# A vision-transformer layer with routed experts: the seven chunks after attention are interleaved more finely, three buffers become five, and GpSimd waits for each four output scatters

## Chip, core and metric

One core of one Trainium2 chip runs the whole layer. The metric is the device time of one execution in microseconds (us). Three runs of the kernel before gave 1163.05 to 1164.26 us, with a median of 1163.65 us.

## What is computed

32 images of 1024 patches become tokens of 64 numbers. Each image goes through single-head attention, a residual sum and a layer norm. Then a mixture of 8 experts follows: each token goes to the one expert with the largest gate probability, and an expert takes at most 5120 tokens.

```
h = tok(x)                                   # (32, 1024, 64)
h = layernorm(h + attention(h))
idx = argmax(softmax(h @ gate_w + gate_b))   # one expert of 8 for each token
pos = place of the token among those of its expert
y = relu(h @ w1[idx] + b1[idx]) @ w2[idx] + b2[idx]
y = nan_to_num(y * prob * (pos < 5120))
out = layernorm(h + y)
```

## The kernel before, in words

There are two kinds of work. **Attention** goes image by image: `run_windows` calls `step(b, ...)` for b from -2 to 33 on every engine, and step b holds the scores of image b with pieces of its neighbours. Two steps after an image's scores, GpSimd (`scatter`, L1279) writes its 1024 normed rows into a DRAM buffer `slots`, sorted by expert, with eight indirect DMAs of 128 rows each. **Experts** go by chunks. A chunk is four units of 256 rows of `slots`, each with its expert's weights. There are NC = 34 chunks. Chunks 0 to 26 are hosted by the steps 6 to 32, one each; `INSIDE` = 27 is the first that isn't. Chunks 27 to 33 come after the last step, in each engine's `rounds`. A table that VectorE makes says which rows and which expert a unit has; chunks 27 and 28 go by the table of image 30, and chunks 29 to 33 (`LAST` = 29) by that of image 31, the last one, so they need its rows in `slots`.

A chunk c passes through these pieces, each a small function of its engine:

- SyncE, `load_chunk` (L405): waits for the table, reads eight numbers of it, waits until the images' rows are in `slots` and until the buffer that chunk c - NBUF used is free (its `b_u_ready` and `b_yT_ready`), and issues twelve DMAs. `NBUF` (L78) is 3.
- ScalarE `rows_beside`, TensorE `rows_turn` and ScalarE `xT_copy`: the rows are turned. TensorE `up` (twice), ScalarE `rectify` (twice), TensorE `down`, ScalarE `sums_copy`: the two matrix products. TensorE `turn_back`: the result is turned back.
- VectorE `weigh`, `finite`, `to_numbers`, `residual_sum`, `centre`; ScalarE `squares`; VectorE `sum_of_squares`; ScalarE `deviation`; VectorE `scaled`: the second layer norm, which ends in one of `NOUT` = 4 output buffers `b_o`. `residual_sum(c)` waits until the scatters of chunk c - 4 have landed.
- GpSimd `spread_out` (L1289): eight indirect DMAs (L1297), each of 128 rows of 64 floats, put the chunk into `out` at its tokens' places. They count on the semaphore `b_scattered[c % 4]`, 16 for each DMA.

The order after the steps is set by the list that `run_windows` (L354) makes: 27, 28, None, None, 29 to 33, None, None. Each round has a chunk c, the chunk `back` one place before it and the chunk `done` two places before. The two None in the middle let chunk 28 go through its last pieces before an engine comes to chunk 29. Within a round TensorE has `rows_turn(c)`, `turn_back(back)`, `up`, `up`, `down`.

On GpSimd's queue (`step`, L1301) a step that hosts a chunk and has a full image (b up to 31) scatters image b - 2 to `slots`, does the residual and the norm of image b - 1, and lays eight `spread_out` DMAs of chunk `chunk_of(b - 2)` around `norm_rows`. In step 32 there is no `spread_out`; chunk 24 gets its own at the end of step 33, behind the eight scatters of image 31. Chunks 25 to 33 are then spread out in `rounds`, with nothing between the eight DMAs of one chunk and of the next but the wait for `b_o_ready`.

Of the kernel before, what the change touches and what calls it, by code (L numbers as in the profile page):

```python
# [16 lines left out]
NB = 32  # L17
# [4 lines left out]
NT = S // P  # L22
# [32 lines left out]
NC = (NB * S // UNIT + E) // 4  # L55

HOST = [*range(6, NB + 1)]
INSIDE = len(HOST)
# [16 lines left out]
UNITS = sum(TAKEN)  # L75
LEFT = max(TAKEN)
LAST = IMAGE.index(NB - 1)
NBUF = 3  # L78
NOUT = 4
WIDE = (P, P, 1, E, E, NT, E, E * E, LEFT, E, E + 1)  # L80
DEEP = (KTOK, D, D, D, E, 1, KA)
# [2 lines left out]
def build(nc, x, posT, wqk, wide, deep, w1, w2, out):  # L84
    slots = nc.dram_tensor("slots", (SLOTS, ROW), F32, kind="Internal").ap()
    with ExitStack() as ctx:
# [209 lines left out]
        exp_done = sem("exp_done")  # L296
# [50 lines left out]
        def run_windows(step, rounds):  # L347

            for b in range(-2, NB + 2):
                step(b, b % 6, lambda k: (b + k) // 3, lambda k: 0 <= b + k < NB)
            order = [chunk_of(NB - 1), chunk_of(NB), *range(INSIDE, LAST), None, None, *range(LAST, NC), None, None]  # L354
            rounds(zip(order[2:], order[1:], order))

        def chunk_of(b):

            return HOST.index(b) if b in HOST else None
# [24 lines left out]
        def _(sp):  # L384
# [73 lines left out]
                if has(3) and has(1) and not has(0):  # L458
                    load_patches(b + 3, 1 - par)

            def rounds(alone):
                for c in range(INSIDE, NC):
                    load_chunk(c)
            run_windows(step, rounds)
# [7 lines left out]
        def _(pe):  # L472
# [125 lines left out]
            def turn_back(c):  # L598
                place = back_place(c)
                pe.wait_ge(b_yT_ready, c + 1)  # L600
                if c >= 1:
                    pe.wait_ge(b_p_ready, c)
                for j in range(CT):
                    last = pe.transpose(place[:, j * P:(j + 1) * P], b_yT[:, j // UT, j % UT * P:(j % UT + 1) * P], c_id[:, :])
                last.then_inc(b_back_done, 1)
# [96 lines left out]
                        if k == 7:  # L702
                            weighted_sum(b, par, 2)

            def rounds(alone):
                for c, back, _ in alone:
                    if c is not None:
                        rows_turn(c)
                    if back is not None:
                        if back == INSIDE - 1:  # L710
                            pe.wait_ge(exp_done, NT * NB)
                        turn_back(back)
                    if c is not None:
                        up(c, 0)
                        up(c, 1)
                        down(c)
            run_windows(step, rounds)


        @block.scalar  # L720
        def _(act):
# [130 lines left out]
                if back is not None and b <= NB:  # L852
                    squares(back)

            def rounds(alone):
                for c, back, done in alone:
                    if done is not None:
                        deviation(done)
                    if c is not None:
                        rows_beside(c)  # L860
                        xT_copy(c)
                        rectify(c, 0)
                        rectify(c, 1)
                        sums_copy(c)
                    if back is not None:
                        squares(back)
            run_windows(step, rounds)


# [3 lines left out]
        def _(dve):  # L873
# [344 lines left out]
                    unit_experts(b - 2)  # L1218
                    unit_places(b - 2)

            def rounds(alone):
                for c, back, done in alone:
                    if done is not None:
                        sum_of_squares(done)
                    if back is not None:
                        weigh(back)
                        finite(back)
                    if done is not None:
                        scaled(done)
                    if back is not None:  # L1230
                        to_numbers(back)
                        residual_sum(back)
                        centre(back)
            run_windows(step, rounds)


        @block.gpsimd
        def _(pool):

            pool.memset(free[:, :, :], 0.0).then_inc(pool_set, 1)  # L1240
            pool.wait_ge(pool_set, 1)
            pool.memset(free[:, :, D + 1:ROW], FAR).then_inc(pool_set, 1)
            pool.wait_ge(w_loaded, 16 * NW)
            pool.wait_ge(const_set, 2)
            for p in range(2):

                pool.tensor_scalar(rows[:, p, :, D + 1], c_tok[:, :], float((p - 2) * S), None, ALU.add)\
                    .then_inc(pool_set, 1)
            pool.wait_ge(pool_set, 4)

            PS = 2

            def residual(n, p):
                wait_apart(pool, t_ready, n + 1)
                wait_apart(pool, v_ready, 2 * n + 2)
                wait_apart(pool, oh_ready, n)
                wait_apart(pool, sq_ready, n)
                pool.tensor_tensor(uc[:, :, :], tt[:, :, :], hh[:, p, :, 0:CG], ALU.add)\  # L1258
                    .then_inc(uc_ready, 1)

            def counted(n, i, ins):
                ins.then_inc(pool_step, 1)
                wait_apart(pool, pool_step, PS * n + i)

            def norm_root(n):

                wait_apart(pool, vs_ready, n + 1)
                counted(n, 1, pool.tensor_scalar(ve[:, :], vs[:, :], 1.0 / D, EPS, ALU.mult, ALU.add))
                pool.tensor_tensor(rstd[:, :], ve[:, :], c_half[:, :], ALU.pow).then_inc(rstd_ready, 1)

            def norm_rows(n, p):
                pool.wait_ge(rstd_ready, n + 1)
                if n >= 2:
                    pool.wait_ge(scattered[p], of_parity(n - 2, p, 16 * NT))
                pool.tensor_tensor(rows[:, p, :, 0:D], uc[:, :, 0:D], per_token(rstd[:, :], D), ALU.mult)
                counted(n, 2, pool.tensor_scalar(rows[:, p, :, D + 1], rows[:, p, :, D + 1], float(2 * S), None,
                                                 ALU.add))

            def scatter(n, p, tiles):  # L1279
                if 0 in tiles:  # L1280
                    wait_apart(pool, prob_ready, n + 1)
                    wait_apart(pool, tail_g, GS * n + GS)
                    wait_apart(pool, pool_step, PS * n + 2)
                for j in tiles:
                    pool.indirect_dma_start(slots, bass.IndirectOffsetOnAxis(ap=idx[:, p, j:j + 1], axis=0),  # L1285
                                            rows[:, p, j, :], None, bounds_check=SLOTS - 1,
                                            oob_is_err=False).then_inc(scattered[p], 16)

            def spread_out(c, tiles=range(NT)):  # L1289
                o = c % NOUT  # L1290
                pool.wait_ge(b_o_ready, c + 1)
                if c == LAST and 0 in tiles:

                    for i in range(NOUT):
                        pool.wait_ge(b_scattered[i], 16 * NT * len(range(i, LAST, NOUT)))
                for j in tiles:
                    pool.indirect_dma_start(out_rows, bass.IndirectOffsetOnAxis(ap=b_ix[:, o, j:j + 1], axis=0),  # L1297
                                            b_o[:, o, j, :], None, bounds_check=T - 1,
                                            oob_is_err=False).then_inc(b_scattered[o], 16)

            def step(b, c, third, has):  # L1301
                par = c % 2

                full = has(0)
                done = chunk_of(b - 2) if full else chunk_of(NB - 2) if b == NB + 1 else None
                if full and done is not None:

                    scatter(b - 2, par, range(4))
                    residual(b - 1, 1 - par)
                    scatter(b - 2, par, range(4, NT))  # L1310
                    norm_root(b - 1)
                    spread_out(done, range(5))
                    norm_rows(b - 1, 1 - par)
                    spread_out(done, range(5, NT))
                    return
                if has(-2):
                    scatter(b - 2, par, range(6 if full else 4))
                if has(-1):
                    residual(b - 1, 1 - par)
                if has(-2):  # L1320
                    scatter(b - 2, par, range(6, NT) if full else range(4, 6))
                if has(-1):
                    norm_root(b - 1)
                    norm_rows(b - 1, 1 - par)
                if has(-2) and not full:
                    scatter(b - 2, par, range(6, NT))
                if done is not None:
                    spread_out(done)

            def rounds(alone):  # L1330
                for c, back, done in alone:
                    if done is not None:
                        spread_out(done)
            run_windows(step, rounds)


# [62 lines left out]
```

## Time and profile before

| | us |
|---|---|
| median of three runs | 1163.65 |
| the profiled execution's own time | 1164.44 |
| span of its trace (first to last instruction) | 1162.6 |
| GpSimd busy, of the span | 697.0 |
| TensorE busy, of the span | 1025.5 |
| start of the first L1297 scatter behind the last scatter to `slots` | 1037.59 |
| start of the last L1297 scatter | 1154.17 |

The trace shows one execution on the core's engines: PE is TensorE's matmul, PEld its weight load, DVE is VectorE, ACT ScalarE, POOL GpSimd and SP SyncE. A q behind an engine (POOLq, SPq) is its sequencer, which issues DMAs and waits. Times are counted from the span's start. The span is 1.8 us shorter than the time of the same execution. In a timeline a row has start, length, engine, line, operation and tiles, and in brackets how long the engine had been idle before it and what ended that. A wait that the profile cannot put down to a releaser is called "issue".

### The profile page before, as it was taken

Reading aid. Unit: us, or ns where it says so; the run is one execution under the profiler, and the core shown is the slowest. Engines: PE = TensorE matmul, PEld = TensorE weight load, DVE = VectorE, ACT = ScalarE, POOL = GpSimd, SP = SyncE. Lnnn points to the kernel's source line nnn. Section 1 sums busy time; section 2 is a strip of 40 time slices with the busy share of each in tenths; the row PEclk is TensorE's granted clock in tenths of the full one; section 3 lists DMA queues with packets and bytes.
Section 4 is the critical chain, followed back from the end, with each engine's and each line's share of the span. In section 5 each row is a group of like instructions: output and inputs, shape, how many; then the busy total and the mean of one; then the engine's idle time right before and its main releaser. Section 6 shows DMA issues by size and latency. Waiting matters only on the chain.

```text
span 1162.6 us, 19281 instructions
## 1 busy us (share of the span) xinstructions
PE 1025.5 (88%) x5534; PEld 582.7 (50%) x5534; DVE 909.4 (78%) x1917; ACT 690.2 (59%) x1072; POOL 697.0 (60%) x696
## 2 busy tenths in 40 slices
PE   3799999999999999999999999999999999744650
PEld 2455555555555555555555555555555554423330
DVE  4657787789898888889898989898888887665451
ACT  2255545666767766676767676766767666543430
POOL 0014444447767676766766667767676776767565
PEclk9999999999999999999999999999999999866775
DMA  4423334444434353544434344434353412024210
GB/s 119 104 69 99 94 88 107 105 105 112 116 85 119 93 132 87 127 102 111 110 97 105 102 115 103 122 84 121 91 133 83 119 53 72 20 75 107 60 31 9
DMA packets 87696, 110.02 MB, mean 95 GB/s; under 512 B 18908, under 2 KB 63919, under 8 KB 87590
## 3 DMA queue, kind: packets, MB, share of 16 engines
q1 hardware_dynamic: 70694, 91.67, 32.9%
q0 software_dynamic: 16896, 17.12, 4.8%
q8 instruction: 45, 0.74, 0.3%
q14 instruction: 61, 0.50, 0.1%
HBM read 40.69 MB, written 18.17 MB: 51 GB/s over the span
## 4 chain that ended last, share of the span: by engine, by line
PE 58%; DVE 27%; issue 7%; ACT 3%; SPq 2%; POOL 1%; DMA 1%; POOLq 0%; DVEq 0%; ACTq 0%
PE p_u L564 15%; DVE mx L951 9%; PE p_st L548 9%; PE p_st L551 7%; PE p_sm L534 5%; PE p_misc L499 4%; PE p_misc L520 4%; PE p_misc L627 3%; PE p_misc L579 3%; PE p_misc L643 2%; DVE ld L1002 2%; POOL out L1297 1%; PE p_sm L643 1%; ACT xh L740 1%; DVE tt L978 1%
## 5 line engine op out<-in xcount | busy, mean ns | idle before, releaser
L1285 POOL DMA_INDIRECT slots<-rows,idx x256 | 261.9, 1023 | 219.8 <-issue 151.0
L951 DVE TENSOR_REDUCE mx<-p_sm 128x1 f32<-128x1024 f32 x252 | 307.2, 1219 | 79.0 <-PE p_sm L534 78.8
L757 ACT ACTIVATE pT<-p_st 128x1024 f32<-128x1024 f32 x256 | 262.0, 1024 | 162.7 <-PE p_st L551 161.3
L1297 POOL DMA_INDIRECT out<-b_o,b_ix x272 | 286.5, 1053 | 103.8 <-issue 72.3
L564 PE MATMUL p_u<-pT,vv 128*64 128x512 f32 x1024 | 262.9, 613 | 0.0
L548 PE MATMUL p_st<-mQ,sK 128*128 128x512 f32 x512 | 184.0, 441 | 5.4 <-ACT pT L757 3.5
L551 PE MATMUL p_st<-mR,sR 72*128 72x512 f32 x512 | 161.8, 397 | 0.0
L534 PE MATMUL p_sm<-sK,mQ 64*128 64x512 f32 x252 | 130.5, 518 | 13.7 <-DVE mx L951 10.0
L548 PEld LDWEIGHTS p_st<-mQ,sK 128*128 128x128 f32 x512 | 79.5, 189 | 103.7 <-issue 85.4
L534 PE MATMUL p_sm<-hi,mQ 64*128 64x512 f32 x252 | 130.4, 517 | 0.0
L798 ACT ACTIVATE b_h<-p_misc,b_w 128x256 f32<-128x256 f32 x244 | 95.6, 474 | 24.2 <-PE p_misc L627 19.6
L551 PEld LDWEIGHTS p_st<-mR,sR 72*128 72x128 f32 x512 | 97.3, 190 | 22.8
L564 PEld LDWEIGHTS p_u<-pT,vv 128*64 128x64 f32 x1024 | 56.5, 135 | 96.2 <-issue 78.7
L534 PEld LDWEIGHTS p_sm<-sK,mQ 64*128 64x128 f32 x252 | 46.8, 186 | 95.2 <-issue 56.6
L735 ACT ACTIVATE hi<-p_misc 128x1024 fp32r<-128x1024 f32 x32 | 32.8, 1024 | 100.0 <-PE p_misc L499 100.0
L1258 POOL TENSOR_TENSOR uc<-tt,hh 128x576 f32<-128x576 f32 x32 | 42.1, 1316 | 77.3 <-DVE tt L978 76.3
L627 PE MATMUL p_misc<-b_xT,b_w 64*128 64x256 f32 x488 | 77.2, 439 | 3.6 <-ACT b_h L798 1.7
L520 PE MATMUL p_misc<-w_px,xt 114*128 114x137 f32 x512 | 78.8, 298 | 0.0
L520 PEld LDWEIGHTS p_misc<-w_px,xt 114*128 114x128 f32 x512 | 65.6, 194 | 15.9 <-issue 15.9
L579 PEld LDWEIGHTS p_misc<-w_j,uu 128*128 128x128 f32 x512 | 62.0, 192 | 5.0 <-ACT uu L762 2.4
L579 PE MATMUL p_misc<-w_j,uu 128*128 128x73 f32 x512 | 61.1, 272 | 1.1 <-ACT uu L762 1.1
L627 PEld LDWEIGHTS p_misc<-b_xT,b_w 64*128 64x128 f32 x488 | 46.6, 206 | 29.5 <-issue 19.0
(184 smaller groups left out, 1527.2 us busy)
## 6 DMA issues: line engine op xcount, KB each, us to landing
mQ<-hi SPq DMA_DIRECT2D x64, 256.0 KB
b_in<-slots SPq DMA_DIRECT2D x136, 66.0 KB
b_w<-in_w SPq DMA_DIRECT2D x136, 65.0 KB
b_w<-in_w SPq DMA_DIRECT2D x136, 64.2 KB
sK<-hi SPq DMA_DIRECT2D x32, 256.0 KB
sK<-lo SPq DMA_DIRECT2D x32, 256.0 KB
mR<-lo SPq DMA_DIRECT2D x32, 256.0 KB, 4.2
sR<-hi SPq DMA_DIRECT2D x32, 256.0 KB, 4.9
```

Of the source, the lines that this page charges most:

```text
L520: last = pe.matmul(p_misc[:, j // 2, (j % 2) * GP:(j % 2 + 1) * GP], xt[0:KTOK, p, t * P:(t + 1) * P], w_px[:, :], start=True, stop=True)
L534: last = pe.matmul(max_place(n, j)[:, a, :], mQ[t][h, j * P:(j + 1) * P], keys[h, a * HALF:(a + 1) * HALF], start=True, stop=True)
L548: pe.matmul(p_st[:, a, :], sK[t][:, k * P:(k + 1) * P], mQ[t][:, a * HALF:(a + 1) * HALF], start=True, stop=False)
L551: last = pe.matmul(p_st[:, a, :], sR[p][0:D + NT, k * P:(k + 1) * P], mR[p][0:D + NT, a * HALF:(a + 1) * HALF], start=False, stop=True)
L564: last = pe.matmul(p_u[c:c + D, a, :], vv[:, p, k, :], pT[k % 4][:, a * HALF:(a + 1) * HALF], start=(r == 0), stop=(r == 3))
L579: last = pe.matmul(p_misc[:, j // 4, (j % 4) * GT:(j % 4 + 1) * GT], uu[:, j * P:(j + 1) * P], w_j[:, :], start=True, stop=True)
L627: pe.matmul(place[:, u, v * UNIT:(v + 1) * UNIT], b_w1[h, r, v, f * P:(f + 1) * P], b_xT[h, v, :], start=True, stop=True).then_inc(b_h_don ...
L757: act.activation(pT[k % 4][:, :], flat(p_st), ACT.Exp).then_inc(exp_done, 1)
L798: act.activation(b_h[:, f, u, v, :], place[:, u, v * UNIT:(v + 1) * UNIT], ACT.Relu, bias=b_w2[:, r, v, u, HB * D + f:HB * D + f + 1]).the ...
L951: dve.tensor_reduce(mx[:, p, j:j + 1], flat(max_place(n, j)), AX.X, ALU.max).then_inc(max_done, 1)
L1285: pool.indirect_dma_start(slots, bass.IndirectOffsetOnAxis(ap=idx[:, p, j:j + 1], axis=0), rows[:, p, j, :], None, bounds_check=SLOTS - 1, ...
L1297: pool.indirect_dma_start(out_rows, bass.IndirectOffsetOnAxis(ap=b_ix[:, o, j:j + 1], axis=0), b_o[:, o, j, :], None, bounds_check=T - 1, ...
```

## The change

`NBUF` becomes 5. The list of rounds goes, and each engine has its own loop over the chunks after attention. TensorE does `up(c, 0)`, `turn_back(c - 1)`, `up(c, 1)`, then turns the rows of chunk c + 1, then `down(c)`. ScalarE and VectorE are interleaved to match; no engine lets chunk 28 run out before chunk 29. On GpSimd step 32 now takes the same path as the steps before it, so that chunk 24 is spread out there (five DMAs ahead of `norm_rows` of image 31, three behind it), and all eight scatters of image 30 go ahead of `norm_root`. `spread_apart` takes the place of `spread_out` for chunks 25 to 33: after each four scatters GpSimd waits until they have landed.

```diff
-NBUF = 3
+NBUF = 5
@@ run_windows
-            order = [chunk_of(NB - 1), chunk_of(NB), *range(INSIDE, LAST), None, None, *range(LAST, NC), None, None]
-            rounds(zip(order[2:], order[1:], order))
+            rounds()
@@ TensorE
-            def rounds(alone):
-                for c, back, _ in alone:
...
+            def rounds():
+                rows_turn(INSIDE)
+                for c in range(INSIDE, NC):
+                    up(c, 0)
+                    if c == INSIDE:
+                        pe.wait_ge(exp_done, NT * NB)
+                    turn_back(c - 1)
+                    up(c, 1)
+                    if c + 1 < NC:
+                        rows_turn(c + 1)
+                    down(c)
+                turn_back(NC - 1)
@@ ScalarE
-            def rounds(alone):
-                for c, back, done in alone:
...
+            def rounds():
+                rows_beside(INSIDE)
+                xT_copy(INSIDE)
+                for c in range(INSIDE, NC):
+                    deviation(c - 2)
+                    rectify(c, 0)
+                    if c + 1 < NC:
+                        rows_beside(c + 1)
+                    rectify(c, 1)
+                    if c + 1 < NC:
+                        xT_copy(c + 1)
+                    sums_copy(c)
+                    squares(c - 1)
+                deviation(NC - 2)
+                squares(NC - 1)
+                deviation(NC - 1)
@@ VectorE
-            def rounds(alone):
-                for c, back, done in alone:
...
+            def rounds():
+                for c in range(INSIDE - 1, NC):
+                    sum_of_squares(c - 1)
+                    weigh(c)
+                    finite(c)
+                    scaled(c - 1)
+                    to_numbers(c)
+                    residual_sum(c)
+                    centre(c)
+                sum_of_squares(NC - 1)
+                scaled(NC - 1)
@@ GpSimd
+            def spread_apart(c):
+
+                o = c % NOUT
+                for h in range(2):
+                    spread_out(c, range(h * NT // 2, (h + 1) * NT // 2))
+                    pool.wait_ge(b_scattered[o], 16 * NT * (c // NOUT) + 8 * NT * (h + 1))
+
             def step(b, c, third, has):
...
-                done = chunk_of(b - 2) if full else chunk_of(NB - 2) if b == NB + 1 else None
-                if full and done is not None:
+                done = chunk_of(b - 2) if b <= NB else None
+                if done is not None:
...
-                if done is not None:
-                    spread_out(done)
-
-            def rounds(alone):
-                for c, back, done in alone:
-                    if done is not None:
-                        spread_out(done)
+
+            def rounds():
+                for c in range(INSIDE - 2, NC):
+                    spread_apart(c)
```

## Rows read from the trace of the kernel before

**Rows 1.** The page: engines over the span, and in 40 equal slices.

```profile
PE 1025.5 (88%) x5534; PEld 582.7 (50%) x5534; DVE 909.4 (78%) x1917; ACT 690.2 (59%) x1072; POOL 697.0 (60%) x696
...
POOL 0014444447767676766766667767676776767565
PEclk9999999999999999999999999999999999866775
```

**Rows 2.** Chain that ended last, from 1140 us: start, us, what.

```profile
1154.17 0.97 POOL out L1297
```

**Rows 3.** Groups by line on GpSimd, 1037 to 1163 us: busy, mean ns, idle before.

```profile
L1297 POOL DMA_INDIRECT out<-b_o,b_ix x80 | 81.9, 1024 | 35.9 <-issue 23.7 <-DVE b_o L1157 12.2
```

**Rows 4.** Timeline of TensorE and VectorE at the gap ahead of chunk 29.

```profile
1067.61 1.09 PE L595 MATMUL p_st<-c_wide,b_x 128*128 128x128 f32 x4 [9.38 <-issue]
...
1082.05 0.69 DVE L1106 TENSOR_TENSOR b_p<-p_st,b_in 128x512 f32<-128x512 f32 x1 [14.09 <-PE p_st L604]
```

**Rows 5.** Timeline of GpSimd, steps 32 and 33, with VectorE's last step for chunk 24.

```profile
1012.54 0.99 POOL L1285 DMA_INDIRECT slots<-rows,idx  x1 [0.17 <-issue]
1013.20 0.69 DVE L1157 TENSOR_TENSOR b_o<-b_c,b_rs 128x512 f32<-128x512 f32 x1
...
1015.91 0.30 POOL L1268 TENSOR_SCALAR ve<-vs 128x8 f32<-128x8 f32 x1 [1.10 <-DVE vs L984]
1016.29 1.73 POOL L1269 TENSOR_TENSOR rstd<-ve,c_half 128x8 f32<-128x8 f32 x1
1018.10 1.17 POOL L1275 TENSOR_TENSOR rows<-uc,rstd 128x512 f32<-128x512 f32 x1
1019.33 0.60 POOL L1276 TENSOR_SCALAR rows<-rows 128x8 f32<-128x8 f32 x1
1020.74 1.51 POOL L1285 DMA_INDIRECT slots<-rows,idx  x1 [0.81 <-POOL rows L1276]
...
1027.37 0.97 POOL L1285 DMA_INDIRECT slots<-rows,idx  x1 [3.84 <-issue]
...
1047.86 0.97 POOL L1297 DMA_INDIRECT out<-b_o,b_ix  x1 [0.30 <-issue]
```

**Rows 6.** The out scatters by line, 1035 to 1163 us: landing counted from the issue's start.

```profile
L1297 POOL DMA_INDIRECT out<-b_o,b_ix x80: 969/972/1352, 1037.6 to 1154.2; - x80
...
DMA to landing us min/median/max: 2.1/2.3/2.9
```

**Rows 7.** The slots tile, whole span: landing of its DMAs.

```profile
DMA to landing us min/median/max: 1.7/1.9/3.6
```

**Rows 8.** Timeline of VectorE and GpSimd around one stall, and GpSimd's widest ordinary gap.

```profile
1007.54 0.96 POOL L1285 DMA_INDIRECT slots<-rows,idx  x1 [1.18 <-issue]
...
1096.17 0.69 DVE L1157 TENSOR_TENSOR b_o<-b_c,b_rs 128x512 f32<-128x512 f32 x1
1097.65 1.11 POOL L1297 DMA_INDIRECT out<-b_o,b_ix  x1 [7.64 <-DVE b_o L1157]
```

**Rows 9.** The program's last line, L86: closing instructions, ns, start.

```profile
L86 POOLq DRAIN  x1: 17835/17835/17835, 1144.6 to 1144.6; - x1
```

**Rows 10.** Timeline of SyncE's queue: the first DMA of chunks 27, 29, 30, 31.

```profile
1024.98 0.33 SPq L425 DMA_DIRECT2D b_in<-slots  x1
...
1046.64 0.34 SPq L425 DMA_DIRECT2D b_in<-slots  x1
...
1057.02 0.34 SPq L425 DMA_DIRECT2D b_in<-slots  x1
...
1067.10 0.34 SPq L425 DMA_DIRECT2D b_in<-slots  x1
```

**Rows 11.** Timeline of ScalarE: first and last piece of chunk 31's load-to-squares.

```profile
1092.72 0.61 ACT L780 ACTIVATE b_x<-b_in 128x512 f32<-128x512 f32 x1
...
1102.03 0.47 ACT L806 ACTIVATE b_yT<-p_sm,b_w 128x256 f32<-128x256 f32 x1 [2.05 <-PE p_sm L643]
```

More of the change, by code:

```diff
@@ L703, in step @@
                             weighted_sum(b, par, 2)
-            def rounds(alone):
-                for c, back, _ in alone:
[L707 to L716, printed above, removed]
+            def rounds():
[10 more added lines that the diff above has]
+                turn_back(NC - 1)
             run_windows(step, rounds)
@@ L853, in step @@
                     squares(back)
-            def rounds(alone):
-                for c, back, done in alone:
-                    if done is not None:
[L858 to L866, printed above, removed]
+            def rounds():
[14 more added lines that the diff above has]
+                deviation(NC - 1)
             run_windows(step, rounds)
@@ L1219, in step @@
                     unit_places(b - 2)
-            def rounds(alone):
-                for c, back, done in alone:
-                    if done is not None:
[L1224 to L1233, printed above, removed]
+            def rounds():
[9 more added lines that the diff above has]
+                scaled(NC - 1)
             run_windows(step, rounds)
@@ L1326, in step, with rounds @@
                     scatter(b - 2, par, range(6, NT))
-                if done is not None:
-                    spread_out(done)
-            def rounds(alone):
-                for c, back, done in alone:
-                    if done is not None:
-                        spread_out(done)
+            def rounds():
+                for c in range(INSIDE - 2, NC):
+                    spread_apart(c)
             run_windows(step, rounds)
```

## The prediction

> **What bounds the kernel now.** I read the page first. TensorE is busy for 88% of the span, but the slices show two regimes: GpSimd goes on to the last slice at 5 to 7 tenths, while in the last five slices TensorE's granted clock averages 5 to 8 tenths, between its two levels of 1.2 and 2.4 GHz, and it is no longer the busy engine [rows 1]. The change leaves the attention steps as they are up to step 31, so the last 160 us decide. The chain of waits says who holds them: its last link is a GpSimd scatter that starts at 1154.17 [rows 2]. Grouped by line, GpSimd between 1037 and the end does nothing but 80 output scatters, 81.9 us of busy time at a mean of 1024 ns [rows 3]. Its idle time is 23.7 us of ordinary gaps, about 0.30 us for each scatter, and only 12.2 us of waiting for VectorE's finished chunk (b_o). So one scatter costs GpSimd 1.02 + 0.30 = 1.32 us and a chunk of eight 10.6 us. The gaps of other engines look large, 9.38 us on TensorE and 14.09 us on VectorE ahead of chunk 29 [rows 4], but GpSimd has a backlog while they last. **GpSimd's queue is the bound of this tail; the chunks are ahead of it for most of the way.**
>
> **The sum is made against** the profiled execution, whose time lies 1.84 us above its span and 0.79 us above the median of the three runs. I carry both differences over.
>
> **Part 1: GpSimd in steps 32 and 33.** Before, step 32 held eight scatters of image 30, with gaps in which it waited for VectorE: 1.10 us ahead of norm_root, 3.84 us ahead of the scatters of image 31 [rows 5]. Chunk 24 is ready for spreading at 1013.9 (VectorE's last step for it starts at 1013.20), so its eight scatters can fill those gaps. From the fifth scatter of image 30 at 1012.54 GpSimd now has: 20 scatters (4 of image 30, 8 of chunk 24, 8 of image 31) by 1.27 us (0.97 and the 0.30 gap), 25.5 us; the two pieces of norm_root, 2.2 us with their gaps; the two of norm_rows and the restart behind them (1.17 + 0.60 + 0.81), 2.6 us. That sums to 30.3 us, and the first scatter of chunk 25 starts at 1042.9 in place of 1047.86: **5.0 us earlier**. What is queued behind: norm_root comes some 1.6 us later, which hides behind VectorE's work ahead of the gate. The scatters of image 31 begin at 1032.5, 5.1 us later than 1027.37; chunk 29, which needs them, can be loaded from about 1043.5 on, and SyncE came to it at 1046.64 before, so nothing is lost. The last scatters of image 30 go earlier, so chunk 27 loads some 6 us before 1024.98 [rows 5, 10].
>
> **Part 2: the pipelined chunks.** With five buffers load_chunk need not wait for the chunk three back. SyncE then issues a chunk every 10.1 to 10.4 us (1046.64, 1057.02, 1067.10), its own rate when nothing stops it [rows 10]. A chunk's rows to its second product took 9.3 us (1092.72 to 1102.03) [rows 11]; in the new order `down(c)` waits behind the load of c + 1 and `squares(c)` behind that of c + 2, so a chunk ends about 11 us behind the load two places on. All this runs at 10.4 us a chunk, and GpSimd, with the waits below, needs 14.3 us. So the pipeline removes at most the 12.2 us of [rows 3] from GpSimd's chain, which I credit in full, and earlier chunks give nothing more. The gaps of [rows 4] are worth nothing for the same reason. `NOUT` is still 4: `residual_sum(33)` waits for chunk 29's scatters, at about 1114, and chunk 33 is wanted on GpSimd at 1157, so this hides too.
>
> If the change stopped here, 72 scatters by 1.32 from 1042.9 would have the last one end at 1137.9 instead of 1155.1, some 17 us of gain: 1146.5 us.
>
> **Part 3: the waits.** Chunks 25 to 33 have two each, 18 in all. Behind each wait the next four scatters are queued, and nobody else waits on GpSimd but the kernel's end. No row shows GpSimd waiting for its own scatter, so I price it from two rows. A scatter lands 2.3 us after its start (2.1 to 2.9) [rows 6]; under the loads of the first 50 us and with VectorE's disturbances the mean is rather 2.4, which I take. Then the sequencer must restart: behind b_o, which ends at 1096.86, GpSimd's scatter starts at 1097.65, 0.79 us later [rows 8]. One half chunk thus takes 3 × 1.32 + 2.4 + 0.8 = **7.16 us** instead of 5.28, and a wait costs 1.88 us. Bounds: landing from 1.7 us (the shortest to slots [rows 7]) to 2.9; restart from 0.30 (the ordinary gap) to 1.18, the widest gap of that kind among the scatters to slots [rows 8]. So a wait costs 0.7 to 2.8 us, and 18 of them 12 to 50 us. I take the middle values as both rows are of the very instruction and queue.
>
> The Trainium skill, DMA: Bandwidth & Descriptors, section "Anatomy of one DMA — SWDGE (gpsimd) path", puts a DMA from GpSimd at about 2.0 us plus its bytes by 436 GB/s, which for these 32 KB is an estimated 2.08 us; by it a half chunk would be 0.32 us shorter and the time 5.7 us less, still slower than before. The trace has 2.3 for the same thing, so the sum goes by the trace.
>
> **Sum.** 18 × 7.16 = 128.9 us from 1042.9, less the last restart: the last landing at 1171.0. Before it was 1154.17 + 2.1 = 1156.3, and the span ended 6.3 us later: GpSimd's closing DRAIN, entered at 1144.6 ahead of its engine, ends at 1162.4 [rows 2, 9]. What it does no row tells. I keep 6.3 us; between 0.2 us (it only waits for the DMAs, which are through) and 7.3 us (it takes as long as from the last scatter's end, and begins behind the wait) nothing is excluded. Span 1177.3, with 1.84 a profiled 1179.1, against the median **1178.3 us**, 14.7 us slower (1.3%). In short: −5.0 (part 1), −12.2 (part 2), +33 (part 3, 17.5 waits by 1.88), and the rest is rounding.
>
> **Rivals.** *Short landings, faster.* Landing was measured with a scatter issued every 1.27 us. If with at most four in flight the part behind the issue shrinks, each half is cheaper; it decides at 1.58 us from start to landing (14.7 / 18 = 0.82 under my 2.4). With 1.27 (0.97 of issue and 0.30) a half is 6.03 us, the last landing 1150.6 and the time 1158. For it: nothing is known of a drained queue, and scatters to slots land in 1.7. Against: the shortest of the landings to out in this stretch is 2.1. Chance 0.09, and 0.05 for landings by 1.7, which give 1165.7, no change.
> *The closing DRAIN goes.* If it only clears what is in flight, it is through when the last wait is: 1172. Chance 0.22.
> *Late chunks.* ScalarE and TensorE now stand behind the next chunk's load; if chunk 26 or 28 comes late, GpSimd idles on top of the waits. Chunk 26 hangs on the load of chunk 28, there at about 1039 (two loads of 10.4 us from 1018.5, when image 30's scatters have landed), and is finished near 1050, while GpSimd wants it at 1057: 7 us of slack. With loads by 14 us instead of 10.4 the slack goes and some 8 us are added: 1186. Chance 0.12.
> *The wait is no wait.* If the count were reached before GpSimd asks, time would be 1146.5. The landing of 2.1 us at least against a 0.97 us issue excludes it: the sequencer asks for the fourth scatter's own sixteen counts. Chance 0.01.
>
> **How the numbers follow.** My forecast, 1174 to 1184, has 0.51. With the short DRAIN and the late chunks the slower side holds 0.85; no change 0.05; faster 0.10. A measurement of this kernel can tell about 0.2% from no change, 2.3 us. The range runs from 1167, which takes in the short DRAIN with landings of 2.1 us, to 1187, the late chunks or a landing of 2.9; outside lie the faster cases, most of the unchanged one and the dearest restarts.
>
> **What would show it.** Right: in GpSimd's timeline chunk 25's first scatter is near 1043, groups of four scatters 7.2 us apart with gaps of 1.9 to 2.6 us between them, b_o never the releaser, and 72 scatters over 128 us. Wrong: gaps under 1.4 us (short landings), b_o as the releaser (late chunks), or a DRAIN that ends within a microsecond of the last landing. SyncE's loads 10.4 us apart and VectorE idle most of the tail would show part 2 done and hidden.

## The result, and the profile after

The changed kernel takes 1180.4 us (median of 7 runs, 1178.0 to 1183.2) against 1163.2 us for the kernel before beside it: a ratio of 1.0155, 95% interval 1.0137 to 1.0174. It is slower: 17.2 us between the medians, some 18 us by the ratio.

The profiled execution took 1183.8 us, with a span of 1182.0 us. Page of the changed kernel, the parts that answer to [rows 1]:

```profile
PE 1026.5 (87%) x5534; PEld 578.2 (49%) x5534; DVE 908.4 (77%) x1917; ACT 689.5 (58%) x1072; POOL 696.7 (59%) x696
...
PE   3899999999999999999999999999999998566400
...
DVE  4557787789898988888898989898989885757700
ACT  2255555666767676676767676767677766445400
POOL 0014445447777676767676676666776767765554
PEclk9999999999999999999999999999999999668755
```

No engine has more work than before, but for 1.0 us on TensorE; GpSimd's busy time is 696.7 us against 697.0. What is new is how it lies: in the last two slices GpSimd is busy for 5 and 4 tenths, and TensorE, VectorE and ScalarE stand at 0. GpSimd's groups by line from 1040 us on, which answer to [rows 3] (the last two columns are its idle time and what ended it):

```profile
L1298 POOL DMA_INDIRECT out<-b_o,b_ix x72 | 73.4, 1020 | 52.7 <-DMA out<-b_o,b_ix 35.3 <-issue 17.4
```

The releaser VectorE's b_o, 12.2 us before, is gone. In its place stands the scatters' own landing: 35.3 us over 17 waits, 2.08 us each. GpSimd's timeline shows the start of the stretch, and one group in the quiet end:

```profile
1015.27 1.32 POOL L1259 TENSOR_TENSOR uc<-tt,hh 128x576 f32<-128x576 f32 x1
1016.76 0.99 POOL L1286 DMA_INDIRECT slots<-rows,idx  x1 [0.17 <-issue]
...
1047.35 0.97 POOL L1298 DMA_INDIRECT out<-b_o,b_ix  x1 [0.30 <-issue]
...
1161.67 0.97 POOL L1298 DMA_INDIRECT out<-b_o,b_ix  x1 [1.97 <-DMA out<-b_o,b_ix]
1162.94 0.97 POOL L1298 DMA_INDIRECT out<-b_o,b_ix  x1 [0.30 <-issue]
1164.22 0.97 POOL L1298 DMA_INDIRECT out<-b_o,b_ix  x1 [0.30 <-issue]
1165.50 0.97 POOL L1298 DMA_INDIRECT out<-b_o,b_ix  x1 [0.30 <-issue]
1168.38 0.97 POOL L1298 DMA_INDIRECT out<-b_o,b_ix  x1 [1.91 <-DMA out<-b_o,b_ix]
...
1172.20 0.97 POOL L1298 DMA_INDIRECT out<-b_o,b_ix  x1 [0.30 <-issue]
```

The second row is the fifth scatter of image 30, at 1012.54 before [rows 5]: this execution came to the tail 4.2 us later. The tail is therefore best read from a mark inside it. I take GpSimd's last residual, the first row, one operation ahead of that scatter. In the kernel before it is this row:

```profile
1011.06 1.32 POOL L1258 TENSOR_TENSOR uc<-tt,hh 128x576 f32<-128x576 f32 x1
```

Before, it starts at 1011.06 and the span ends 151.5 us later; after, at 1015.27 and 166.7 us later. **The tail itself grew by 15.2 us.**

The waits can be taken apart. The chain of work that ended last, at the wait ahead of the scatter that starts at 1161.67, has the landing of the scatter issued at 1158.73 (start, length):

```profile
1158.73 2.16 DMA out<-b_o,b_ix
```

It lands at 1160.89, and the next scatter starts 0.78 us later. The scatter's own 0.97 us taken off, 2.16 − 0.97 + 0.78 is the gap of 1.97 us that the row shows.

The last line of the program, which answers to [rows 9]:

```profile
L86 POOLq DRAIN  x1: 7262/7262/7262, 1174.5 to 1174.5; - x1
```

SyncE's queue, first DMA of chunks 29, 30, 31 and 32, which answers to [rows 10]: 10.0 to 10.6 us apart, where 10.1 to 10.4 was the pace before, so the waits on GpSimd do not hold the loads.

```profile
1048.54 0.33 SPq L424 DMA_DIRECT2D b_in<-slots  x1
...
1058.57 0.34 SPq L424 DMA_DIRECT2D b_in<-slots  x1
...
1068.96 0.33 SPq L424 DMA_DIRECT2D b_in<-slots  x1
...
1079.57 0.34 SPq L424 DMA_DIRECT2D b_in<-slots  x1
```

### The profile page after: what moved, and what is told of

Its sections match the earlier page's. It is cut to its first block and busy times, and to the rows that moved or that the text cites. A ratio compares the mean times of both kernels' runs of the same rounds, so it can differ in the third digit from the quotient of the medians.

```text
span 1182.0 us, 19298 instructions
## 1 busy us (share of the span) xinstructions
PE 1026.5 (87%) x5534; PEld 578.2 (49%) x5534; DVE 908.4 (77%) x1917; ACT 689.5 (58%) x1072; POOL 696.7 (59%) x696
## 5 line engine op out<-in xcount | busy, mean ns | idle before, releaser
L626 PE MATMUL p_misc<-b_xT,b_w 64*128 64x256 f32 x488 | 74.2, 425 | 3.3 <-ACT b_h L797 1.7
```

The lines of the kernel that those rows point to most:

```text
L626: pe.matmul(place[:, u, v * UNIT:(v + 1) * UNIT], b_w1[h, r, v, f * P:(f + 1) * P], b_xT[h, v, :], start=True, stop=True).then_inc(b_h_don ...
```

## The experiments

The theory: GpSimd's queue is the chain of the tail; the two reorderings shorten it by some 15 us; each wait for a landing puts 1.8 us on it. The rivals: the new order is what costs; without the waits the chunks are the bound; it is the wait as an instruction and not the landing that costs. The tail in this table runs from the start of GpSimd's last residual to the end of the span; "72" is the time from the start of the first to the start of the last of the last 72 output scatters. Both are read from one profiled execution of each kernel; two executions of the kernel without waits differ by 0.7 us in the tail and 1.0 us in the 72. Each ratio is to runs of the kernel before on the same chip, whose medians lie between 1163.2 and 1164.9 us.

| kernel | us, median | ratio to before (95%) | tail | 72 |
|---|---|---|---|---|
| before | 1163.2 | | 151.5 | 106.3 |
| changed | 1180.4 | 1.0155 (1.0137 to 1.0174) | 166.7 | 124.9 |
| no_waits | 1149.7 | 0.9881 (0.9847 to 0.9915) | 135.5 | 94.8 |
| lagged_waits | 1151.1 | 0.9891 (0.9856 to 0.9926) | 135.5 | 94.9 |
| one_wait | 1162.4 | 0.9997 (0.9973 to 1.0021) | 148.8 | 106.8 |
| wait_per_two | 1210.8 | 1.0398 (1.0366 to 1.0430) | 198.4 | 156.3 |
| before_with_waits | 1186.3 | 1.0189 (1.0151 to 1.0226) | 173.4 | 126.8 |
| no_waits_old_step | 1154.8 | 0.9920 (0.9888 to 0.9951) | 140.8 | 95.3 |
| before_new_step | 1163.7 | 1.0013 (0.9986 to 1.0041) | 152.2 | 111.8 |
| no_waits_three_buffers | 1146.9 | 0.9863 (0.9814 to 0.9912) | 137.5 | 97.0 |
| before_five_buffers | 1163.0 | 1.0000 (0.9978 to 1.0022) | 151.3 | 106.0 |

**The waits taken away.**

```diff
-                for h in range(2):
-                    spread_out(c, range(h * NT // 2, (h + 1) * NT // 2))
-                    pool.wait_ge(b_scattered[o], 16 * NT * (c // NOUT) + 8 * NT * (h + 1))
+                spread_out(c)
```

> The changed kernel without its 18 waits: eight scatters of a chunk back to back, as before. Theory (a wait costs GpSimd its gap of 2.08 us in place of 0.30, and all 72 scatters lie on the chain): 17 x 1.78 = 30 us and 1.3 us at the closing DRAIN come back, 1149 us (1146 to 1153), faster than before by 14. Rival 1 (the new order of the chunks or of step 32 is what costs): 1175 to 1181. Rival 2 (without the waits the chunks become the bound): 1154 to 1160, with VectorE's b_o as the releaser of GpSimd's gaps.

Measured 1149.7 us. GpSimd's waits from 1044 us on:

```profile
POOL out L1298 <- issue: 22.5, 68, 2.0
POOL out L1298 <- DVE b_o L1160: 1.4, 3, 0.8
```

So without its waits the change is 1.2% faster than the kernel before, and b_o holds GpSimd for 1.4 us in all: the chunks do not become the bound. Both rivals fall. One gap of 2.0 us is left among the 22.5. GpSimd's timeline has it ahead of chunk 29:

```profile
1086.23 0.97 POOL L1298 DMA_INDIRECT out<-b_o,b_ix  x1 [0.31 <-issue]
...
1089.23 0.97 POOL L1298 DMA_INDIRECT out<-b_o,b_ix  x1 [2.02 <-issue]
```

There `spread_out` waits for all earlier scatters to land (L1296), and chunk 29's b_o was ready before: VectorE's step for it starts at 1085.23 and takes 0.69 us. The kernel before has the same wait, which the account of it ahead of the prediction leaves out, hidden behind the wait for b_o. The change so adds 16 gaps between the first and the last scatter, not 17: (124.85 − 94.84) / 16 = **1.88 us for each wait**. Of these 30.0 us, 28.5 are longer gaps, 1.78 us for each wait, and some 1.4 are longer scatters (73.4 us of busy time in all against 72.0).

**The waits alone, on the kernel before.**

```diff
@@ GpSimd, rounds of the kernel before (`spread_apart` as in the change)
-                        spread_out(done)
+                        spread_apart(done)
```

> The kernel before with the waits alone put on chunks 25 to 33. Theory: from the first scatter of chunk 25 at about 1047.9 the 72 scatters take the 127 us that they take in the changed kernel, and the stalls of 12.2 us for b_o vanish under them: 1183 us (1180 to 1186). Rival 1 (the new order costs, not the waits): 1163 to 1166. Rival 2 (the waits add to the old stalls): 1163 + 31 = 1194.

Measured 1186.3 us, 3 us over the forecast and just outside its range; the kernel before beside it took 1164.9. The 72 scatters take 126.8 us where 127 were forecast, and b_o is no releaser in that stretch any more:

```profile
POOL out L1297 <- DMA out<-b_o,b_ix: 37.7, 17, 3.6
```

The first rival falls, and the second is 8 us off. The waits alone cost 22 us of tail here (173.4 against 151.5), as 12.2 us of old stalls vanish under them.

**Fewer and more waits.** One behind each eight scatters, and one behind each two:

```diff
@@ one_wait
-                for h in range(2):
-                    spread_out(c, range(h * NT // 2, (h + 1) * NT // 2))
-                    pool.wait_ge(b_scattered[o], 16 * NT * (c // NOUT) + 8 * NT * (h + 1))
+                spread_out(c)
+                pool.wait_ge(b_scattered[o], 16 * NT * (c // NOUT + 1))
@@ wait_per_two
-                for h in range(2):
-                    spread_out(c, range(h * NT // 2, (h + 1) * NT // 2))
-                    pool.wait_ge(b_scattered[o], 16 * NT * (c // NOUT) + 8 * NT * (h + 1))
+                for h in range(4):
+                    spread_out(c, range(h * NT // 4, (h + 1) * NT // 4))
+                    pool.wait_ge(b_scattered[o], 16 * NT * (c // NOUT) + 4 * NT * (h + 1))
```

> The changed kernel with one wait for each eight scatters instead of two. Theory (a fixed price for each wait): 9 waits fewer by 1.78 us, 1164.4 us (1162 to 1167). If the price grows with what is in flight, more comes back per wait removed: below 1160; if a wait is cheap and something else costs, 1175 or more.

> The changed kernel with a wait behind each two scatters, 36 in all. Theory (a fixed price for each wait): 18 more by 1.78 us, 1212 us (1208 to 1217). Rival (a short burst lands sooner, so the price falls): below 1205.

Measured 1162.4 and 1210.8 us. Over the 94.84 us of the kernel without waits, 7 further gaps cost 11.9 us and 34 further gaps 61.5 us: 1.70 and 1.81 us each. GpSimd's waits with one behind each two scatters:

```profile
POOL out L1298 <- DMA out<-b_o,b_ix: 71.4, 35, 2.7
```

71.4 us over 35 waits is 2.04 us a gap, as with four scatters between them (2.08): a shorter burst lands no sooner, and the price is about the same for each wait. The rival of short landings falls.

**Waits that are met already.**

```diff
-                for h in range(2):
-                    spread_out(c, range(h * NT // 2, (h + 1) * NT // 2))
-                    pool.wait_ge(b_scattered[o], 16 * NT * (c // NOUT) + 8 * NT * (h + 1))
+                q = (c - 1) % NOUT
+                spread_out(c, range(NT // 2))
+                pool.wait_ge(b_scattered[q], 16 * NT * ((c - 1) // NOUT + 1))
+                spread_out(c, range(NT // 2, NT))
+                pool.wait_ge(b_scattered[q], 16 * NT * ((c - 1) // NOUT + 1))
```

> The changed kernel with 18 waits that are met already: each half chunk waits for the scatters of the chunk before, not for its own. Theory (what costs is the landing and the restart of a stalled queue, not the wait as an instruction): as without waits, 1149 us (1146 to 1153). Rival (the wait itself restarts the queue, 0.5 us each over the ordinary gap): 1158.

Measured 1151.1 us, with the same tail (135.5 us) and the same 72 (94.9 us) as without waits. GpSimd's gaps are the ordinary ones again, but for the 2.1 us ahead of chunk 29:

```profile
POOL out L1298 <- issue: 22.8, 69, 2.1
```

Eighteen wait instructions whose counts are there already cost nothing that shows. What costs is the emptied queue: a landing, and then the restart.

**The two reorderings apart.** First GpSimd's old steps with the new rounds, then the new steps in the kernel before:

```diff
@@ no_waits_old_step: on top of no_waits
-                done = chunk_of(b - 2) if b <= NB else None
-                if done is not None:
+                done = chunk_of(b - 2) if full else chunk_of(NB - 2) if b == NB + 1 else None
+                if full and done is not None:
...
+                if done is not None:
+                    spread_out(done)
@@ before_new_step: the kernel before
-                done = chunk_of(b - 2) if full else chunk_of(NB - 2) if b == NB + 1 else None
-                if full and done is not None:
+                done = chunk_of(b - 2) if b <= NB else None
+                if done is not None:
...
-                if done is not None:
-                    spread_out(done)
```

> The changed kernel without waits, and with GpSimd's steps 32 and 33 as before (chunk 24 behind the scatters of image 31). Theory: GpSimd's first scatter of chunk 25 is 5 us later and nothing makes up for it, 5 us over the kernel without waits, some 1154 us (1151 to 1157). Rival (the chunks are the bound once the waits are gone): no difference to the kernel without waits, within 1.5 us.

> The kernel before with the changed steps 32 and 33 of GpSimd alone. Theory: GpSimd reaches its backlog's end 5 us sooner, but chunk 30 is finished at the same time, so the wait for b_o grows from 7.6 to some 12.6 us and the time stays: 1163 us (1161.5 to 1164.5). Rival (GpSimd's queue bounds the tail throughout): 1158.

Measured 1154.8 us (tail 140.8, 5.3 us over the kernel without waits) and 1163.7 us (tail 152.2 against 151.5). GpSimd's waits of the second:

```profile
POOL out L1297 <- DVE b_o L1157: 18.1, 5, 12.0
```

The longest wait for b_o is 12.0 us where it was 7.6: GpSimd saves 5 us in step 32 and waits them away. (The expectation calls the late chunk 30; it is chunk 29, the sixth b_o from chunk 24.) So the move of chunk 24 is worth 5 us only together with the pipelined chunks, and these alone (with five buffers) are worth 11 us of tail (140.8 against 151.5).

**The buffers.** Three in place of five in the kernel without waits, and five in place of three in the kernel before (`NBUF` alone):

> The changed kernel without waits and with three chunk buffers, not five. Theory (the loads run ahead of GpSimd either way): within 2 us of the kernel without waits, 1149 to 1151. Rival (a load that waits for the chunk three back makes the chunks late): 1155 or more, with b_o as the releaser of GpSimd's gaps.

> The kernel before with five chunk buffers and nothing else. In the profiles so far GpSimd's last residual, where the tail begins, comes at 1009 to 1015 us in the kernels with five buffers and at 1005 to 1012 us in those with three. Theory (five buffers do nothing before the tail, and little in it, as the chain of the rounds sets the chunks' pace): no difference to the kernel before, 1162 to 1166 us, the ratio's interval holding 1. Rival (five buffers cost in the attention part): 3 to 4 us more, 1167, with the last residual 3 to 4 us later. Second rival (loads limit the chunks of the kernel before, so that earlier loads help): 1158 or less.

Measured 1146.9 and 1163.0 us. The first lies below its forecast of 1149 to 1151 and 2.8 us from the kernel without waits, its four runs from 1144.1 to 1154.4. In a later pair on one chip the kernel without waits took 1151.5 us (ratio to before 0.9888, 0.9851 to 0.9926) with five buffers and 1151.2 us (0.9891, 0.9849 to 0.9933) with three:

> The changed kernel without waits once more, beside the kernel with three buffers on one chip. Theory (five buffers bring nothing once GpSimd is the bound): the two within 2 us of each other, 1146 to 1150. Rival (five buffers cost or bring something): more than 3 us apart.

> The changed kernel without waits with three buffers, beside the one with five on one chip. Theory: within 2 us of it; by the part behind GpSimd's last residual, three buffers 1 to 2 us longer. Rival: more than 3 us apart.

Both lie above the 1146 to 1150 that the first of them states, and within 2 us of each other. The tail is 1.5 to 2 us longer with three (137.5 and 137.7 against 135.5 and 136.2), which no median shows. In the whole time no effect of five buffers is shown, in either kernel; the interval of before_five_buffers leaves room for 2.6 us.

**The closing DRAIN.**

```diff
@@ closing_memset: on top of no_waits
+        closing = sb("closing", [P, 8])
...
                 for c in range(INSIDE - 2, NC):
                     spread_apart(c)
+                pool.memset(closing[:, :], 0.0)
```

> The changed kernel without waits, with a memset of 128x8 on GpSimd behind its last scatter. Question: what the 7.26 us of GpSimd's closing DRAIN hang on. If they come at the engine's end whatever ran last: DRAIN of 7.3 us behind the memset, 1150 us (1148 to 1152). If they belong to a scatter as the last instruction: DRAIN well under 1 us and 1143 us. If the first other instruction behind scatters pays: a memset that starts or ends some 7 us late, a short DRAIN, 1150 us.

Measured 1150.7 us. The memset in GpSimd's timeline of that kernel:

```profile
1140.91 0.14 POOL L1338 MEMSET closing<- 128x8 f32 x1
```

And the DRAIN on the program's last line (its length in ns, then its start):

```profile
L86 POOLq DRAIN  x1: 21412/21412/21412, 1126.9 to 1126.9; - x1
```

The DRAIN ends at 1126.9 + 21.4 = 1148.3, 7.3 us behind the memset's end at 1141.05. So it ends 7.3 us behind GpSimd's last work, be that a scatter or a memset.

## Why the prediction was right, point by point

**What bounds the kernel** held: GpSimd's queue is the chain of the changed kernel's tail, and the other engines' work hides behind it. In the kernel before, the chunks share that chain, as before_new_step shows: there 5 us saved on GpSimd alone went into a longer wait for b_o.

**Part 1** forecast 30.3 us from the fifth scatter of image 30 to the first of chunk 25; it took 1047.35 − 1016.76 = 30.6 us. Taken back alone it costs 5.3 us where 5.0 was forecast. Chunk 29's load began 31.8 us behind that mark, forecast 31.0.

**Part 2** was credited with the 12.2 us of stalls. Alone it gave 10.7 us of tail: the wait ahead of chunk 29, which b_o had hidden, comes to light (a gap of 2.7 us in no_waits_old_step) and takes part of it back. In the change its gain hides under the waits: b_o holds up no output scatter of chunks 25 to 33 in the changed kernel. "If the change stopped here" was put at 17 us of gain; no_waits shows 16 us of tail and 1.2% of the time, some 14 us.

**Part 3**: a half chunk was put at 7.16 us; from 1047.35 to 1168.38 there are 17, 7.12 us each. A wait was put at 1.88 us, and between the changed kernel and the one without waits it is 1.88; that two decimals agree is luck, as the second profile of the kernel without waits (72 scatters in 95.8 us) gives 1.82. The restart of 0.8 was right, 0.78 in the chain. The landing of 2.4 was a little high: 2.10 to 2.16 us behind 1136, and an estimated 2.3 in the mean, from the mean gap of 2.08 with 0.97 to 1.0 of issue and 0.78 of restart. With its 2.4 and 0.8 a gap would be 2.2. The figure of the Trainium skill, DMA: Bandwidth & Descriptors, section "Anatomy of one DMA — SWDGE (gpsimd) path", by which a half chunk was 0.32 us shorter, would have given 6.84 us. The mean landing is nearer to the row's 2.3 [rows 6], the landings of the quiet end are nearer to the Trainium skill's 2.08. In the changed kernel the 17 gaps of this sum are there; as a difference to the kernel before the count was one too high: the wait ahead of chunk 29 was there already.

**The closing stretch** was the term that was off. 6.3 us behind the last landing were kept; the DRAIN takes 7.26 us, and now stands behind the last wait (1174.5 to 1181.8), the upper bound that was named. Before, it was entered early and ended 7.3 us behind the last scatter's end, so that it covered the landing. From the last scatter's start to the end of the span it is 9.8 us, where 8.7 were forecast and 8.4 were measured before. The rival in which it shrinks (1172) falls, as do late chunks.

The sum from that fifth scatter to the end of the span was forecast at 164.8 us and is 165.2. So close an agreement is in part luck: the half chunks were 0.7 us too long in all, and the closing stretch was 1.1 us too short. In the short form of the sum, 12.2 us for part 2 (10.7 measured) and 33 for the waits (16 by 1.88 and 1.3 at the close, 31.4) were both some 1.5 us too much, about the size of the one wait ahead of chunk 29, and this cancels. The median moved 17.2 us, some 2 us more than the tail. That rest does not lie in the tail: the last residual starts anywhere between 1005 and 1015 us in the profiles. With five buffers it is 1008.8 to 1015.3 (nine profiles), with three 1005.3 to 1012.4 (five); before_five_buffers has it at 1008.8 and shows no change of the time. Whether the buffers have a part in these 2 us is not shown, and what else sets this start was not tried.

## What to carry to other kernels

Here a wait for the queue's own scatters empties the queue, and its price is the part of the landing behind the issue plus the restart, in place of the ordinary gap: 1.7 to 1.9 us, whether two, four or eight scatters stand between two waits. On the queue that bounds a stretch it is paid each time, less the stalls that it covers (before_with_waits), while a wait on a count of one chunk earlier cost nothing that shows. A reordering may be worth nothing alone (the move of chunk 24: 0) and its full price beside another (5 us); ask of each what the chain meets next. The best version here is the change without its waits, 1149.7 us, 1.2% faster than the kernel before and 2.6% faster than the one with them; whether it has five buffers or three makes no difference that the times show.

## What was not expected

GpSimd's closing DRAIN ends 7.2 to 7.3 us behind the last instruction on it in the ten kernels that do not wait for their last scatters, the one with the memset of 0.14 us among them. In the four that do wait, it lasts 7.262 us to the nanosecond, and it ends 8.6 us behind the last scatter. All fourteen profiles end with it; the last wait on GpSimd moves it back by 1.3 us. What it does in this time no run shows.
